# Attention values held in strips of the array, mask in row strips, bias folded, first group placed early

**Profiler page.** How to read it: one execution, slowest core, us unless ns; L and a number is a source line. 1 busy time by engine, 2 the same in 40 slices (tenths; PEclk the granted TensorE clock), 3 DMA queues, 4 the chain that set the end, 5 groups by cost and what they waited for, 6 DMA issues and landing times.

```text
span 777.8 us, 14129 instructions
## 1 busy us (share of the span) xinstructions
PE 537.4 (69%) x4371; PEld 444.6 (57%) x4371; DVE 420.9 (54%) x1319; ACT 289.6 (37%) x689; POOL 263.1 (34%) x244
## 2 busy tenths in 40 slices
PE   5899840699398822998379988616999457730992
PEld 3588710477176711998268876415999335520872
DVE  5445461364568471554667676443554467772552
ACT  3434350465265301665035545301433233300561
POOL 5231027155154243234312213071333233135353
PEclk9555585699778555999599999856999765555896
DMA  8510041220122101120101111011110111001212
GB/s 339 175 39 17 0 166 48 53 66 25 54 87 89 55 24 52 47 54 17 55 2 56 37 48 51 13 48 42 43 42 18 55 35 51 17 18 51 60 51 94
DMA packets 27343, 44.64 MB, mean 57 GB/s; under 512 B 5182, under 2 KB 16976, under 8 KB 26888
## 3 DMA queue, kind: packets, MB, share of 16 engines
q1 hardware_dynamic: 22136, 34.73, 14.5%
q0 software_dynamic: 4992, 8.48, 3.4%
q10 hardware_dynamic: 144, 0.52, 0.2%
HBM read 30.39 MB, written 15.14 MB: 59 GB/s over the span
## 4 chain that ended last, share of the span: by engine, by line
PE 58%; DVE 14%; POOL 9%; issue 8%; DMA 6%; ACT 4%; SPq 1%; DVEq 0%; POOLq 0%; ACTq 0%
POOL xs L428 8%; PE PS L540 7%; PE PS L814 4%; PE PS L528 4%; PE PS L800 4%; PE PS L816 4%; PE PS L817 3%; PE PS L785 3%; PE PS L787 3%; PE PS L792 3%; PE PS L601 2%; DMA yb<-ys 2%; PE PS L611 2%; PE PS L662 2%; PE PS L653 2%
## 5 line engine op out<-in xcount | busy, mean ns | idle before, releaser
L434 POOL DMA_INDIRECT ys<-yo,dest_i x92 | 90.5, 984 | 166.1 <-ACT yo L1079 155.6
L353 POOL TENSOR_TENSOR WB<-pack,WB 128x512 fp32r<-128x512 f32 (+3 forms) x32 | 61.6, 1924 | 109.2 <-ACT WB L926 109.2
L428 POOL DMA_INDIRECT xs<-XM,slot_i x64 | 63.4, 990 | 89.0 <-ACT XM L871 55.4
L1465 DVE TENSOR_TENSOR hlo<-PS,hhi 128x256 fp32r<-128x256 f32 (+2 forms) x92 | 48.3, 525 | 82.0 <-ACT hhi L1072 81.9
L768 PE MATMUL PS<-con,xt 128*128 128x128 f32 x92 | 27.7, 301 | 86.2 <-DMA xt<-xs 86.2
L814 PE MATMUL PS<-WB,hhi 128*128 x253 | 71.2, 281 | 3.0 <-issue 0.6
L816 PE MATMUL PS<-WB,hhi 128*128 x253 | 70.6, 279 | 0.0
L817 PE MATMUL PS<-WB,hlo 128*128 x253 | 69.7, 276 | 0.0
L540 PEld LDWEIGHTS PS<-v,probT 128*128 128x128 f32 x320 | 63.7, 302 | 7.2 <-issue 7.0
L540 PE MATMUL PS<-v,probT 128*128 128x36 f32 (+1 forms) x320 | 64.8, 379 | 4.0 <-ACT probT L919 3.6
L1086 ACT ACTIVATE xhi<-PS 128x128 fp32r<-128x128 f32 x92 | 25.3, 275 | 107.0 <-PE PS L768 107.0
(11 more groups left out here) (193 smaller groups left out, 1252.0 us busy)
## 6 DMA issues: line engine op xcount, KB each, us to landing
xt<-xs SPq DMA_DIRECT2D x92, 65.0 KB
pack<-in_pack SPq DMA_DIRECT2D x8, 544.0 KB, 3.8
xs<-hb SPq DMA_DIRECT2D x1, 4225.0 KB, 18.9
yb<-ys SPq DMA_DIRECT2D x8, 512.0 KB, 4.4
pack<-in_pack SPq DMA_DIRECT2D x8, 512.0 KB, 3.7
pack<-in_pack SPq DMA_DIRECT2D x8, 320.0 KB, 2.9
pack<-in_pack SPq DMA_DIRECT2D x8, 256.0 KB, 2.6
wid<-in_wide SPq DMA_DIRECT2D x1, 2048.0 KB, 8.9
```

What stands on the lines that cost most here:

```text
L353: ins = pool.tensor_tensor(WB[:, at + PW[l] + M:at + 2 * PW[l]], pack[u][:, 0:W], WB[:, at + M:at + PW[l]].bitcast(F32), ALU.subtract)
L428: pool.indirect_dma_start(xs, bass.IndirectOffsetOnAxis(slot_i[:, 2 * t + k:2 * t + k + 1], 0), XM[:, t, k, :], None).then_inc(s["scattere ...
L434: pool.indirect_dma_start(ys, bass.IndirectOffsetOnAxis(dest_i[:, j:j + 1], 0), yo[r][:, :], None, bounds_check=2 * N - 1, oob_is_err=Fals ...
L1465: dve.tensor_tensor(hlo[j % 3][:, 0:W], psHT[:, j % 2, 0:W], hhi[j % 3][:, 0:W].bitcast(F32), ALU.subtract).then_inc(s["h_split"], 1)
```

**Starting point.**

| | before |
|---|---|
| time, median of 3 | 774.95 us (773.55 to 775.4) |
| profiled execution, its own time | 779.65 us |
| its span | 777.8 us |
| TensorE busy, matmuls | 537.4 us (69%) |
| VectorE busy | 420.9 us (54%) |
| ScalarE busy | 289.6 us (37%) |
| GpSimd busy | 263.1 us (34%) |
| layer 0 attention, 25 to 84 us | TensorE busy 57.1 of 59 us, granted clock 0.50 |
| layer 2 attention within 378 to 500 us | TensorE busy 104.1 of 122 us, granted clock 0.94 |
| layer 3 attention within 612 to 686 us | TensorE busy 44.2, VectorE 54.1 of 74 us, granted clock 0.55 |

**Computes.**

```python
    x = x + _L0_xattn_ref(_layernorm(x, axis=-1), ctx_1024, ctx_1024, mask_Bx1xS2_bf1, ...)
    x = x + _L0_ffn_ref(_layernorm(x, axis=-1), ...)
...
    scores = jnp.einsum('bhqd,bhkd->bhqk', q, k) / jnp.sqrt(jnp.float32(dk))
    scores = jnp.where(m, scores, jnp.float32(-1000000000.0))
    att = jax.nn.softmax(scores, axis=-1)
    out = jnp.einsum('bhqk,bhkd->bhqd', att, v)
    return out @ Wo + bo
```

**Change tried.** Value products (layers 0, 1 and 3): the values become the stationary operand, 32 columns at a time, and the transposed probabilities move through. The result comes out transposed, 32 feature rows per strip m, so the transpose of the output goes. The softmax sums of layers 0 and 1 come from further matmuls with a constant of zeros and ones, already spread over the feature rows; in layer 3 VectorE divides ahead of the transposes. The mask is stored four times, on partitions 0, 32, 64 and 96, so that its four matmuls use four row strips. The value bias is multiplied with the output weights once and added to the output bias. Group 0 is chosen, ranked and placed in the last passes of attention in layers 1 to 3.

```diff
-                    for j in range(H // 2):
...
-                        mm = pe.matmul(psO[:, 2 * w * j:2 * w * (j + 1)].rearrange("p (b c) -> p b c", b=2),
-                                       probT[:, j, :],
-                                       v2[dk][:, bass.ds(t, 1), :, w * j:w * (j + 1)].rearrange("p a b c -> p (a b) c"),
...
+                    for b in range(2):
+                        cols = slice(b * S, (b + 1) * S)
+                        for u in range(U):
+                            for m in range(4):
+                                w = v2[8][:, 2 * t + b, m, u, :] if dk == 8 else v2[16][:, 2 * t + b, m, :]
+                                mm = pe.matmul(psO[32 * m:32 * m + 32, cols], w, probT[:, U * m + u, cols],
+                                               start=(u == 0), stop=(u == U - 1), skip_group_check=True)
+                    if l < 3:
+                        for u in range(2):
+                            for m in range(4):
+                                mm = pe.matmul(psO[32 * m:32 * m + 32, P:2 * P], c("den8")[:, 32 * u:32 * u + 32],
+                                               probT[:, 2 * m + u, :], start=(u == 0), stop=(u == 1),
+                                               skip_group_check=True)
...
-                    pe.transpose(psM[:, 0:P], on[:, :], c("ident")).then_inc(s["ot_done"], 1)
...
-                            mm = pe.matmul(psG[:, g, :].rearrange("p (h k) -> p h k", h=heads), bselb[:, :],
-                                           mbias[:, l, t:t + 1, :].to_broadcast([2, heads, S]),
+                            mm = pe.matmul(psG[:, g, :].rearrange("p (h k) -> p h k", h=heads), bselb[32 * g:32 * g + 2, :],
+                                           mbias[32 * g:32 * g + 2, l, t:t + 1, :].to_broadcast([2, heads, S]),
...
+            def value_bias(l):
...
+                pairs = [(PARAMS["bv2"][0] + j, wid[:, 3072 + j * P:3072 + (j + 1) * P]) for j in range(8)] if l == 2 \
+                    else [(PARAMS[f"bv{l}"][0], attn_w(l, 3))]
+                for a, w in pairs:
+                    mm = pe.matmul(psB, par[:, a:a + 1].to_broadcast([P, P]), w, start=(a == pairs[0][0]),
+                                   stop=(a == pairs[-1][0]))
...
+                    if l and fin == T - 1:
+                        ranks(l, 0)
```

On VectorE, `normalise_out` and the order of routing:

```diff
-                        for b in range(2):
-                            q = slice(b * S, (b + 1) * S)
-                            ins = dve.reciprocal(sm[q, 1, 0:H].rearrange("p (j h) -> p j h", h=2),
-                                                 blocks[q, :, b, 2 * dk:2 * dk + 2])
...
+                    link(dve.reciprocal(rden[:, :], psO[:, P:2 * P]))
...
+                    dve.tensor_tensor(oT[:, 0, :], psO[:, 0:P], rden[:, :], ALU.mult).then_inc(s["ot_ready"], 1)
...
-                    dve.scalar_tensor_tensor(pnorm[:, 0:W], gated[:, :], 0.0, prob[:, 0:W],
+                    link(dve.tensor_tensor(heads(pnorm[:, 0:W], H), heads(prob[:, 0:W], H),
+                                           sm[:, 1, 0:H].unsqueeze(2).to_broadcast([P, H, S]), ALU.mult))
+                    dve.scalar_tensor_tensor(pnorm[:, 0:W], gated[:, :], 0.0, pnorm[:, 0:W],
                                              ALU.not_equal, ALU.mult).then_inc(s["nz_ready"], 1)
...
+                    if l and fin == T - 1:
+                        choose(l, 0)
+                    if l < 3 and fin is not None:
                         normalise_out(fin)
...
+                    if l and fin == T - 1:
+                        place(l, 0)
```

More of the change, by code:

```diff
@@ L32 @@
 Q_SCALE3 = 16 ** -0.5
-PAIR = {8: 2 * 8 + 2, 16: 2 * 16}
 HIDDEN = [256, 352, 512, 192]
@@ L73 @@
 N_CONST = columns(CONSTS, [("ident", P), ("hmask8", 4), ("hmask16", 2),
-                           ("upper", 64), ("limit", E), ("choice", 2 * E), ("before", P), ("bsel", P), ("half", 2),
+                           ("upper", 64), ("limit", E), ("choice", 2 * E), ("before", P), ("bsel", P), ("den8", 64), ("den16", 32),
                            ("region", E), ("blocks", E), ("upto", E * E), ("tile", NT), ("expert", E),
@@ L114, in build @@
         onesb = sb("onesb", [P, P], BF16)
-        bselb = sb("bselb", [2, P], BF16)
-        mrow = sb("mrow", [2, 2, T * S], U8)
-        mbias = sb("mbias", [2, 2, T, S], BF16)
+        bselb = sb("bselb", [P, P], BF16)
+        mrow = sb("mrow", [P, 2, T * S], U8)
+        mbias = sb("mbias", [P, 2, T, S], BF16)
         gat = sb("gat", [P, T, S])
-        cx = sb("cx", [P, T, 2, 2 * S])
-        ctv = sb("ctv", [P, P])
+        cx = sb("cx", [P, N])
         kt = sb("kt", [P, N])
@@ L127, in build @@
         kt2 = km[:, 0, :].rearrange("p (j b k) -> p j b k", j=8, b=2)
-        v2_both = sb("v2", [P, 2 * T * P // 16 * PAIR[8]])
-        v2 = {dk: v2_both[:, 0:2 * T * P // (2 * dk) * PAIR[dk]].rearrange("p (t b c) -> p t b c", t=T, b=2)
-              for dk in (8, 16)}
+        v2_both = sb("v2", [P, 2 * T * 8 * 32])
+        v2 = {8: v2_both[:, :].rearrange("p (n m u c) -> p n m u c", m=4, u=2, c=32),
+              16: v2_both[:, 0:2 * T * 4 * 32].rearrange("p (n j c) -> p n j c", j=4, c=32)}
+        b2raw, b2cut = v2_both[:, 0:BIAS], v2_both[:, BIAS:2 * BIAS]
         below_top, exps_r, score_r, keep_r, rank_r, square_sum, slot_f = (
@@ L170, in build @@
             probT = sb("probT", [P, 8, P], within=attn)
-            on = sb("on", [P, P], within=attn)
+            rden = sb("rden", [P, P], within=attn)
             oT = sb("oT", [P, 8, P], within=attn)
-            cx0 = sb("cx0", [P, N], within=attn)[:, :]
-            qt2 = cx0.rearrange("p (j q) -> p j q", j=8)
+            qt2 = sb("qt2", [P, 8, P], within=attn)
             scratch = probT[:, :, :].rearrange("p j q -> p (j q)")
@@ L203, in build @@
         psO = PS[:, 6, :]
+        psB = PS[:, 6, 2 * P:3 * P]
         psM = PS[:, 7, :]
@@ L306, in _ @@
                 sp.wait_ge(s["map_ready"], l + 1)
+                if l == 1:
+                    sp.dma_start(b2raw, bias2).then_inc(s["load_bias"], 16)
                 for j in range(NT):
@@ L331, in _ @@
         def _(pool):
+            pool.memset(mrow[:, :, :].rearrange("p l n -> p (l n)").bitcast(I32), 0).then_inc(s["mrow_ready"], 1)
             pool.memset(v2_both[:, :], 0.0).then_inc(s["zeros_ready"], 1)
-            pool.wait_ge(s["zeros_ready"], 1)
             pool.wait_ge(s["load_con"], 16)
-            pool.tensor_copy(v2[8][:, :, :, :].rearrange("p t b (j c) -> p (t b) j c", c=PAIR[8])[:, :, :, 16:18],
-                             c("half").unsqueeze(1).unsqueeze(1).to_broadcast([P, 2 * T, 8, 2])
-                             ).then_inc(s["zeros_ready"], 1)
             pool.tensor_copy(beforeb[:, :], c("before"))
-            pool.tensor_copy(bselb[:, :], c("bsel", 2))
+            pool.tensor_copy(bselb[:, :], c("bsel"))
             pool.memset(onesf[:, :], 1.0)
@@ L421, in _ @@
                     cut_made()
+                if l == 2:
+                    pool.wait_ge(s["bias_ready"], 1)
+                    pool.memset(v2_both[:, 0:2 * T * 4 * 32], 0.0).then_inc(s["zeros_ready"], 1)
                     pool.wait_ge(s["xs_zeroed"], 16)
@@ L454, in keys_values @@
                 for h in range(2):
[L455 to L460, removed]
-                mm.then_inc(s["k_done"], 1)
-                if l == 0:
-                    pe.wait_ge(s["cx_ready"], 1)
-                for t in range(T):
-                    for b in range(2):
[L466 to L469, removed]
+                    mm = pe.matmul(psW[:, h, :], attn_w(l, 1), cx[:, h * HALF:(h + 1) * HALF], start=True, stop=True)
+                mm.then_inc(s["k_done"], 1)
+                for n in range(2 * T):
+                    for h in range(2):
+                        mm = pe.matmul(psH[h * S:(h + 1) * S, n // 4, (n % 4) * P:(n % 4 + 1) * P],
+                                       cx[:, n * S:(n + 1) * S], attn_w(l, 2), start=True, stop=True,
+                                       skip_group_check=True)
+                mm.then_inc(s["v_done"], 1)
             def gate_factors():
@@ new lines, in weigh_values @@
+                    if l < 3 and t == 0:
+                        pe.wait_ge(s["bo_ready"], l + 1)
+                    pe.wait_ge(s["pt_ready"], 2 * a + 2)
+                    U = 2 if dk == 8 else 1
+                    for b in range(2):
[5 more added lines that the diff above has]
+                                               start=(u == 0), stop=(u == U - 1), skip_group_check=True)
@@ L544, in weigh_values, with output @@
+                    if l < 3:
+                        for u in range(2):
+                            for m in range(4):
+                                mm = pe.matmul(psO[32 * m:32 * m + 32, P:2 * P], c("den8")[:, 32 * u:32 * u + 32],
+                                               probT[:, 2 * m + u, :], start=(u == 0), stop=(u == 1),
+                                               skip_group_check=True)
```

(107 more changed lines are left out.)

89 lines of the change are left out of this document (20 added, 69 removed).

**Forecast.** TensorE was taken to bound layer 0's attention. Gains of 16 (layer 0), 8 (layer 1), 3 (layer 3), 9 and 3 (routing), less 2 for added work, made 37 us: 738 us, from 722 to 757.

**Outcome.** The kernel now needs 3.6% less time.

The changed kernel takes 746.68 us (744.48 to 750.06, 3 runs) against 774.95 (773.55 to 775.4): a ratio of 0.9644, 95% interval 0.9583 to 0.9706. Its profiled execution spans 744.8 us, 33.0 less than before. Where some executions of a kernel were over 1.5% slower than its fastest, medians and ranges are over all of them and ratios over the others.

A forecast was written before the change was run, and what follows sets the result against it.

The forecast's parts named there:

- Fewer full weight loads, four strips at once: Value products of a layer 0 tile: 1.2 us at full clock instead of 1.95, 2.1 at half instead of 3.26.
- The strongest way to a slower kernel: Strips take turns: 5.0 us at full clock, 10 at half, kernel near 835 us; slower by over 0.3%: 0.07.
- Layer 0: 16 us forecast: Layer 0 attention: shorter value products, mask 0.6 us less, one transpose 0.2 less; 8 x 2.0 = 16 us gained.
- Layer 1: 8 us forecast: Layer 1 attention, partly at full clock with VectorE nearly as busy and gaining a wide reciprocal: 8 us gained.
- Layer 3: 3 us gained forecast: Layer 3's VectorE and ScalarE loop loses the wait for value products, gains one 128x512 multiply: 3 us gained.
- Routing: 9 us and 3 us forecast: Layers 1 to 3: group 0 scattered earlier gives 3 us each, 9 in all; choice before last normalisation, 3 more.
- Added work: 2 us forecast: Added bias products, mask loads and clears cost about 2 us.

**Why the prediction was right, and where it was not.**

Forecast were 738 us, 722 to 757, and a faster kernel; it took 746.68. The direction and the range held. Several terms of the sum did not: layer 0 gave 12.5 us more than its term, layer 3 gave 9.5 less, and the added work cost 6.7 more. That they nearly cancelled is luck.

**The main cause of the measured gain** is that the attention of layers 0 and 1, which TensorE mostly paced before, fell from 129.7 to 90.4 us together, by 39.3 us. Two things lie in this: shorter work for TensorE and a higher granted clock. A tile's value products, with the softmax sums, went from 3.47 to 1.94 us at half clock and from 1.95 to 1.10 at full. That this time counts is shown by the changed kernel with the old products computed once more beside the new ones: it took 774.43 us, as long as the kernel before (ratio 0.9949, 0.9901 to 0.9997), and those two attentions grew by 27.7 us. The mask in row strips is not enough: added alone to the kernel before, it gave 769.53 us (ratio 0.9917). No run put the old products in place of the new.

**Fewer full weight loads, four strips at once.** It was said that sixteen 128x128 loads a tile set the old time and that 48 short matmuls in four strips would take 1.2 us at full and 2.1 at half clock. They took 1.10 and 1.94. This step held. The Trainium skill, TensorEngine Tiling (Array Packing), section Key Properties, says that tiles of the array load weights and multiply in parallel; the trace agrees, with 1.10 us against 1.80 when the same matmuls were ordered strip after strip. The Trainium skill, TensorE: Matmul & The Clock Gate, section "LDWEIGHTS (loading the stationary operand)", says that a weight load costs by its columns. The traces agree in direction: at full clock a load of 128 columns took 186 ns in the kernel before, one of 32 columns 106 to 110 in the changed one, and even the strips in turn took no longer than the old products' 1.95 us.

**The price of strips in turn.** The strongest way to a slower kernel, that the four strips take turns, was put at 5.0 us a tile at full clock and 835 us. With the strips in turn the products needed 1.80 us a tile and the kernel 756.3. The step was wrong: it multiplied the time of layer 2's 64x64 products, 1.26 us a tile, by four as if their overlap were complete.

**Layer 0: 16 us forecast, 28.5 measured.** The forecast took 2.0 us off each tile at the clock of before. That step was about right: at half clock the tile went from 7.85 to near 6.0 us (an estimate: with the mask on one strip 6.66 were measured, of which 0.63 are the mask). One reading in it was not: the mask matmuls were read as 1.36 us, but take 0.96; the other 0.40 are the transpose of the output. What the term left out is the clock. The granted clock of layer 0's attention went from 0.52 to 0.96, and with it the tile to 4.22 us, where VectorE is busy all through it. How much of the 3.63 us a tile is the clock depends on the order in which one counts. Clock first: the old tile took 4.80 us wherever it ran at 2.4 GHz, so 3.05 are the clock and 0.58 the new form. Form first: about 1.8 each.

Why the clock was low before is only half known. In both kernels it fell to half at about 26 us, after TensorE had stood idle for the first tile's softmax. It rose again by 30 to 38 us in the changed kernel and in the variants with the mask unstripped or the strips in turn, and the moment moves: with an edit to layer 3 alone, layer 0 took 41.93 us at 0.84 instead of 38.91 at 0.96. In the kernel before it stayed at 0.50 until the attention ended, though TensorE worked without pause. It was not the mask matmuls alone (0.88 with them put back on one strip), and it was not that products of heavy loads hold it down (0.86 with them added, and with the mask alone in row strips they ran at full clock from 42 to 58 us). The Trainium skill, TensorE: Matmul & The Clock Gate, section "What's actually happening", says that the clock is throttled by default and released by TensorE's activity; by that rule a TensorE that works without pause should have had its full clock, and here the measurement decides: 0.50 from 25 to 84 us, with TensorE busy for 57.1 of these 59. What held it there stays open, and so does whether the new form raised it.

**Layer 1: 8 us forecast, 10.8 measured.** Of these, about 2.7 belong to the first group's choice, which now stands ahead of the last normalisation: with the routing put back, layer 1 took 54.17 us instead of 51.49. The 8.1 that are left match the term, but not by its reasons alone: the granted clock rose from 0.70 to 0.81, which the term did not count, and with the mask back on one strip layer 1 took 56.69 us at 0.72. The two were not separated.

**Layer 3: 3 us gained forecast, 6.5 lost.** This is the step that failed with its sign. The reasoning set the end of a wait against one added 128x512 multiply on VectorE and did not ask what GpSimd does at that moment. The multiply took 1.72 to 1.79 us in seven of eight tiles, because it stands still while GpSimd cuts expert weights into high and low parts: when these cuts were moved to where VectorE takes statistics and the sum, the multiply took 0.69 us, the tile 6.00 instead of 7.32, and the kernel 739.28 us. Before, the last VectorE instruction of most tiles began 0.1 to 0.5 us after the cut had ended, and it took 0.69 us in six of eight. Without the meeting, layer 3 would have gained 2.3 us (57.93 us against 60.26 before), near the 3 forecast. The Trainium skill, SBUF — State Buffer, section Who interferes with whom, says that a VectorE instruction with two SBUF inputs contends with a GpSimd instruction that reads SBUF, and that such contention is an exclusive lock; the trace agrees: the multiply reads probabilities and reciprocals from SBUF, began during a cut of 1.53 us and ended 0.54 us after it.

**Routing: 9 us and 3 us forecast, 9.7 measured** with the routing put back alone. The scatters of group 0 did leave the path, but this gave 7.2 us by the two traces and not 9, and the earlier choice gave 2.7 in layer 1. In layer 3 the new order cost 1.7 us of attention.

**Added work: 2 us forecast.** The start, layer 0's routing and the stretches with the experts lost 8.7 us. Of this, 3.9 are layer 0's routing. There VectorE's eight scalings of the rows take 6.06 us (from 66.73 us) instead of 2.14, since they meet GpSimd's cuts of the computed gate weights (67.78 to 72.71 us). Before, these cuts started at 96.81, when the scalings were over. They now start 4.8 us after the end of attention instead of 6.4, as TensorE's products for these weights took 3.62 us instead of 5.25. That is read from the traces and was not tested; the other 4.8 us stay open.

**What to carry to other kernels.**

Price a stage at both clocks before summing, and look for the engine that sets the pace once the first one is relieved: here VectorE, at 4.22 us a tile. An instruction added to VectorE costs what it costs beside GpSimd, not alone; look in the timeline for what GpSimd does at that moment, and where its work is not urgent, make it wait for a better one: here VectorE's statistics and sum took 0.29 and 0.69 us with the cut beside them as without it. A kernel that becomes faster moves its engines against one another, so that old near misses can turn into collisions, as the traces suggest for layer 0's routing.

**What the runs showed of the hardware.**

- Matmuls on four 32-column strips: 32 of 64 columns and 16 of 128 took 1.10 us interleaved and 1.80 us strip after strip, at full clock: a factor of 1.6.
- A reciprocal of 128x128 from PSUM took 0.96 us on VectorE, where a multiply of the same size took 0.29.
- TensorE kept a granted clock of 0.50 from 25 to 84 us while it was busy for 57.1 of these 59 us (layer 0 of the kernel before).
- Layer 0's attention with the same instructions took 38.91 us in one trace and 41.93 in another, at granted clocks of 0.96 and 0.84.
- A VectorE multiply of 0.69 us took 1.72 when it met a GpSimd cut of 1.53 us. In layer 1 a VectorE instruction on 128x4 elements took 2.34 us instead of 0.17 beside a cut of 2.51.
